# Decoder layer with routed experts: batch 2's output, routing and index writes in another order, sums on GpSimd, 24 products without use

### Which function is being tuned?

```python
x = x + attn(layernorm(x), W_qkv, b_qkv, W_o, b_o)          # softmax over the queries, causal
x = x + cross_attn(layernorm(x), ctx, ctx, Wq, bq, ...)     # softmax over the keys
# experts, on layernorm(x):
scores = einsum('bsd,de->bse', x, Wr) + br
_, topk_idx = top_k(scores, 2)
indicator = one_hot(topk_idx, E).sum(-2)
weights = softmax(where(indicator > 0, scores, -inf))
for i in range(E):
    h = relu(einsum('bsd,dh->bsh', x * indicator[..., i:i+1], W1[i]) + b1[i])
    out = out + (einsum('bsh,hd->bsd', h, W2[i]) + b2[i]) * weights[..., i:i+1]
```

### Which lines change?

The output steps of batch 2 (`oq0` to `wo`), the transposes and router scores of batches 0 and 1 (`NT 0`, `RT 0`) and their places (`PS 0`) come in earlier slots; the part of `places` that the second routing alone uses becomes `carry` (`PX 0`). GpSimd writes three index columns, then norms batch 2, then writes the rest, with two weight steps moved behind the writes. `add_pairs` moves from VectorE to GpSimd, each sum as two instructions. TensorE runs 24 products of 512 bf16 columns ahead of the first sorted rows.

```diff
--- before.py
+++ after.py
@@ -58,6 +58,10 @@
 SEQ = tuple([("S", j) for j in range(NS)] + [("D", e) for e in range(NE)])
 ROUTED = ((0, 2 * TPB), (2 * TPB, ST), (ST, NT))
+FIRST_OUT = 3
+WARM = 24
 TWO_ONES = 1.0 + 0x3F80 / 2.0 ** 23
 SCALE_X = float(DH) ** -0.5
@@ -263,7 +267,7 @@
             sem(n) for n in ("s_tab", "s_init", "s_copied", "s_hot", "s_pos", "s_spare"))
         s_xs, s_xr = sem("s_xs"), [sem(f"s_xr{i}") for i in range(3)]
         s_ovw = [sem(f"s_ovw{i}") for i in range(2)]
-        s_b2T, s_yev = sem("s_b2T"), sem("s_yev")
+        s_b2T, s_yev, s_gate = sem("s_b2T"), sem("s_yev"), sem("s_gate")
         s_rank, s_rank_ev = sem("s_rank"), sem("s_rank_ev")
         s_ys = [sem(f"s_ys{i}") for i in range(2)]
         s_yg, s_sum = [sem(f"s_yg{i}") for i in range(B - 1)], sem("s_sum")
@@ -328,14 +332,17 @@
             units = [("oq0", b - 1), ("oT0", b - 1), ("oq1", b - 1), ("oT1", b - 1), ("wo", b - 1)] if b else \
                 [("V", last, 2), ("V", last, 3), ("Z", last, 2), ("Z", last, 3), ("PJ", last), ("n2T", last), ("q", last)]
             tail = {}
-            for g, unit in zip(((0, 0, 1, 2, 3, 5.5, 6.5), (1.5, 2.5, 3, 4.5, 5.5), (0.5, 1.5, 2, 3, 3.5), (0.5, 1, 1.5, 2, 2.5))[b], units):
+            for g, unit in zip(((0, 0, 1, 2, 3, 5.5, 6.5), (1.5, 2.5, 3, 4.5, 5.5), (0.5, 1.5, 2, 3, 3.5), (-1, 0, 0.5, 1.5, 2))[b], units):
                 tail.setdefault(g, []).append(unit)
             more = {(1, 4): [("WS", 0, 0)], (1, 5): [("WS", 0, 1)], (1, 6): [("WS", 0, 2)],
                     (1, 7): [("WS", 0, 3), ("BT", 0)], (2, 0): [("WS", 0, 4)], (2, 1): [("WS", 0, 5)],
                     (2, 2): [("WS", 0, 6)], (2, 3): [("WS", 0, 7)], (2, 4): [("XC", 0)], (2, 5): [("W2", 0, 0)],
-                    (2, 7): [("W2", 0, 1)], (3, -0.5): [("NT", 0)], (3, 0): [("RT", 0), ("XC", 1)],
-                    (3, 1): [("W2", 0, 2)], (3, 2): [("PS", 0)], (3, 3): [("W2", 0, 3)], (3, 4): [("NT", 1)],
-                    (3, 5): [("RT", 1), ("XC", 2)], (3, 6): [("W2", 0, 4)], (3, 6.5): [("PS", 1)]}
+                    (2, 7): [("W2", 0, 1), ("NT", 0)], (3, 0): [("XC", 1), ("PS", 0)], (3, 1): [("W2", 0, 2)],
+                    (3, 2): [("PX", 0)], (3, 3): [("W2", 0, 3)], (3, 4): [("NT", 1)], (3, 5): [("RT", 1), ("XC", 2)],
+                    (3, 6): [("W2", 0, 4)], (3, 6.5): [("PS", 1)]}
+            if b == last:
+                slots.append([("CO", b - 1, 3), ("RT", 0), ("oq0", b - 1)])
             for g in range(HP):
                 maxima_now, turn = max_plan.get((B + b, g), ([], []))
                 slot = [("CS", b, g, 0)] + tail.get(g - 0.5, []) + more.get((b, g - 0.5), []) + maxima_now[:1] + [("CS", b, g, 1)]
@@ -343,7 +350,7 @@
                     slot += tail.get(g, [])
                 if g in (2, 4, 6):
                     slot += [("CO", b, g // 2 - 1)]
-                if g == 0 and b >= 1:
+                if g == 0 and 1 <= b < last:
                     slot += [("CO", b - 1, 3)]
                 slot += maxima_now[1:2] + turn + (tail.get(g, []) if b else []) + maxima_now[2:] + more.get((b, g), [])
                 slots.append(slot)
@@ -357,11 +364,10 @@
         x_kind = [SEQ[tiles[0]][0] for tiles in x_units]
         slots.append([("CO", last, 3), ("oq0", last), ("oT0", last), ("W2", 0, 5), ("oq1", last), ("oT1", last),
-                      ("wo", last), ("W2", 0, 6), ("OV", 0)])
+                      ("wo", last), ("W2", 0, 6), ("OV", 0), ("WU", 0)])
         beside = {(0, 1, "h"): [("W2", 0, 7)], (2, 0, "h"): [("NT", 2)], (2, 1, "h"): [("RT", 2)],
                   (3, 0, "h"): [("EX", 0)], (3, 1, "h"): [("GS", 0), ("EX", 1)], (4, 0, "h"): [("EX", 2)],
-                  (4, 1, "h"): [("GT", 0)], (5, 1, "h"): [("WT", 0), ("GS", 1)],
-                  (NS + 6, 0, "h"): [("CB", 0)], (NS + 6, 1, "h"): [("CB", 1)], (NS + 7, 0, "h"): [("CB", 2)]}
+                  (4, 1, "h"): [("GT", 0)], (5, 1, "h"): [("WT", 0), ("GS", 1)]}
         y_done = {}
         for i in range(len(SEQ) + 1):
             slot = [("X", x) for x, tiles in enumerate(x_units) if x == i == 0 or x and tiles[0] == i + 1]
@@ -684,6 +690,17 @@
                 pool.wait_ge(s_n3, t + 1) if c == 0 else pool.wait_ge(s_copied, t // TPB + 1)
                 pool.indirect_dma_start(xs, bass.IndirectOffsetOnAxis(pos_i[:, t, c:c + 1], 0),
                                         xrow[:, t, c, :], None).then_inc(s_xs, 16)
+            def add_pairs(b):
+                pool.wait_ge(s_yg[b], 16)
+                pool.wait_ge(s_gate, b // 2 + 1)
+                pool.wait_ge(s_n3, TPB * (b + 1))
+                for c in range(2):
+                    for t in range(TPB * b, TPB * b + TPB):
+                        row = yg[:, 2 * t + c, :]
+                        step(pool.tensor_scalar(row, row, gate[:, 2 + c, t:t + 1], None, ALU.mult))
+                        pool.tensor_tensor(resid[:, t, :], row, resid[:, t, :], ALU.add).then_inc(s_sum, 1)
+                    pool.wait_ge(s_sum, 2 * TPB * b + TPB * (c + 1))
             def collect(j):
@@ -746,16 +763,20 @@
             first_low(6)
             norm_3(1)
             first_low(7)
-            for i in range(4):
-                second_weights(i)
+            second_weights(0)
+            second_weights(1)
             pool.wait_ge(s_init, 16)
-            for t in range(ROUTED[0][1]):
-                for c in range(2):
-                    dispatch(t, c)
+            early = [(t, c) for t in range(*ROUTED[0]) for c in range(2)]
+            for t, c in early[:FIRST_OUT]:
+                dispatch(t, c)
             norm_3(2)
+            for t, c in early[FIRST_OUT:]:
+                dispatch(t, c)
             for t in range(*ROUTED[1]):
                 for c in range(2):
                     dispatch(t, c)
+            second_weights(2)
+            second_weights(3)
             second_weights(4)
             second_weights(5)
             norm_3(3)
@@ -763,6 +784,8 @@
             second_weights(7)
             for j in range(NS):
                 collect(j)
+            for b in range(B - 1):
+                add_pairs(b)
         @block.tensor
         def _(pe):
@@ -1080,6 +1103,12 @@
                             c0 = CAP * n + P * h
                             last = pe.transpose(ps[:, X_BANK, c0:c0 + P], xr[:, 2 * j + h, 0:D], ident[:, :])
                 last.then_inc(s_gt, 1)
+            def warm():
+                pe.wait_ge(s_px, last_in(1, enumerate(score_banks)) + 1)
+                for i in range(WARM):
+                    pe.matmul(ps[:, 1, :], ident_b[:, :], mask[:, :, :], start=True, stop=True)
             def hidden(i, u):
@@ -1176,6 +1205,8 @@
                         rows_in(b)
                     elif kind == "B2":
                         second_bias()
+                    elif kind == "WU":
+                        warm()
                     elif kind == "PS":
                         ranks(b)
                     elif kind in ("NT", "RT", "BT", "WT", "YT", "YO"):
@@ -1602,6 +1633,7 @@
                 step(dve.tensor_scalar(gate[:, 2, ts], gate[:, 1, ts], 1.0, None, ALU.add))
                 step(dve.reciprocal(gate[:, 2, ts], gate[:, 2, ts]))
                 step(dve.tensor_tensor(gate[:, 3, ts], gate[:, 1, ts], gate[:, 2, ts], ALU.mult))
+                dve.sem_inc(s_gate, 1)
             def gates():
@@ -1656,14 +1688,16 @@
                 t0, t1 = ROUTED[g]
                 dve.tensor_scalar(pos_i[:, t0:t1, :].rearrange("p t c -> p (t c)"), slot_f[:, 0:n], -1.0, None,
                                   ALU.add).then_inc(s_pos, 1)
-                if g == 0:
-                    step(dve.tensor_tensor(base[:, :], now, delta, ALU.mult))
-                    step(dve.tensor_tensor(base[:, :], base[:, :], tile0[:, :], ALU.add))
-                    step(dve.tensor_scalar(edge[:, :], now, float(CAP), float(CAP), ALU.mult, ALU.add))
-                    step(dve.tensor_reduce(taken[:, :], now, AX, ALU.add))
-                    step(dve.tensor_scalar(start[:, :], taken[:, :], float(CAP), float(CAP * NE), ALU.mult, ALU.add))
-                    step(dve.tensor_tensor(full[:, :], start[:, :].to_broadcast([P, NE]), edge[:, :], ALU.subtract))
+            def carry():
+                now, delta = over[:, 0, :], shift[:, 0, :]
+                step(dve.tensor_tensor(base[:, :], now, delta, ALU.mult))
+                step(dve.tensor_tensor(base[:, :], base[:, :], tile0[:, :], ALU.add))
+                step(dve.tensor_scalar(edge[:, :], now, float(CAP), float(CAP), ALU.mult, ALU.add))
+                step(dve.tensor_reduce(taken[:, :], now, AX, ALU.add))
+                step(dve.tensor_scalar(start[:, :], taken[:, :], float(CAP), float(CAP * NE), ALU.mult, ALU.add))
+                step(dve.tensor_tensor(full[:, :], start[:, :].to_broadcast([P, NE]), edge[:, :], ALU.subtract))
             def spares():
@@ -1715,15 +1749,6 @@
                 dve.wait_ge(s_n3, NT)
```

(12 more changed lines are left out.)

### Where does the old version spend its time?

The page is one execution under the profiler, slowest core; times in us unless marked ns, Lnnn a source line. Parts: engine busy times, 40 slices in busy tenths (PEclk is TensorE's granted clock), DMA queues, the critical chain, the costliest instruction groups (busy, mean ns, idle before and its releaser), DMA issues.

```text
span 334.9 us, 5929 instructions
## 1 busy us (share of the span) xinstructions
PE 279.0 (83%) x2035; PEld 206.1 (62%) x2035; DVE 197.3 (59%) x471; ACT 184.1 (55%) x513; POOL 136.4 (41%) x188
## 2 busy tenths in 40 slices
PE   5799999999989898978996886804539989988984
PEld 2677777877866675645553343402229989988973
DVE  3768564556297866774674752521453675565564
ACT  1779767378556663654576687503314555544431
POOL 7990460317032004310387854274381346544000
PEclk9999999999999999999998999775957999999999
DMA  8800035511950100010592700010062634500302
GB/s 241 192 1 3 4 46 66 64 15 41 229 116 0 48 2 3 3 33 17 152 251 54 231 0 5 1 40 24 18 178 78 230 116 138 187 18 11 96 0 64
DMA packets 27291, 25.24 MB, mean 75 GB/s; under 512 B 3866, under 2 KB 20332, under 8 KB 27260
## 3 DMA queue, kind: packets, MB, share of 16 engines
q1 hardware_dynamic: 24462, 22.46, 25.7%
q0 software_dynamic: 1216, 1.61, 1.6%
q10 hardware_dynamic: 1584, 0.80, 0.9%
HBM read 12.49 MB, written 4.80 MB: 52 GB/s over the span
## 4 chain that ended last, share of the span: by engine, by line
PE 57%; DVE 18%; issue 9%; DMA 5%; POOL 5%; ACT 3%; SPq 3%; POOLq 0%; ACTq 0%; DVEq 0%
PE ps L873 6%; PE ps L799 5%; PE ps L800 5%; PE ps L801 5%; PE ps L906 5%; PE ps L918 4%; PE ps L951 4%; DVE mneg L1534 3%; PE ps L988 3%; PE ps L1135 3%; POOL xs L685 3%; PE ps L880 2%; SPq L478 2%; PE ps L1137 2%; DVE hid_lo L1705 2%
## 5 line engine op out<-in xcount | busy, mean ns | idle before, releaser
L1254 ACT ACTIVATE p<-ps,negmax 128x256 f32<-128x256 f32 (+1 forms) x128 | 52.7, 426 | 25.2 <-DVE negmax L1505 24.9
L1534 DVE TENSOR_REDUCE mneg<-ps 128x2 f32<-128x512 f32 x64 | 42.5, 684 | 19.7 <-PE ps L951 19.6
L1284 ACT ACTIVATE px<-ps 128x512 f32<-128x512 f32 x64 | 36.2, 599 | 19.1 <-PE ps L973 18.8
L1505 DVE TENSOR_REDUCE negmax<-ps 128x2 f32<-128x512 f32 (+1 forms) x48 | 32.9, 686 | 19.6 <-PE ps L875 12.4
L1705 DVE SCALAR_TENSOR_TENSOR hid_lo<-ps,hid_hi 128x512 fp32r<-128x512 f32 x42 | 28.6, 689 | 25.7 <-ACT hid_hi L1327 25.6
L1327 ACT ACTIVATE hid_hi<-ps 128x512 fp32r<-128x512 f32 x42 | 25.1, 598 | 33.7 <-PE ps L801 33.6
L692 POOL DMA_INDIRECT ys<-yrow,xr x26 | 25.4, 976 | 27.5 <-DVE yrow L1711 21.3
L951 PE MATMUL ps<-k_st,q_mem 128*128 128x256 bf16 x128 | 24.8, 278 | 10.1 <-DVE mneg L1534 7.6
L596 POOL TENSOR_SCALAR tmp<-mv 128x2 f32<-128x2 f32 x8 | 1.8, 230 | 68.7 <-DVE mv L1529 68.5
L1240 ACT CAST t_hi<-ps 128x512 fp32r<-128x512 f32 x32 | 18.8, 592 | 19.5 <-PE ps L801 18.5
L1254 ACT ACTIVATION_READ_ACCUMULATOR p<-ps,negmax 128x1 f32 x128 | 26.6, 208 | 0.0
(11 more groups left out here) (268 smaller groups left out, 761.1 us busy)
## 6 DMA issues: line engine op xcount, KB each, us to landing
ovw<-w_hi SPq DMA_DIRECT2D x10, 256.0 KB, 3.0
ovw<-w_lo SPq DMA_DIRECT2D x10, 256.0 KB, 3.1
w_raw<-in_L_ffn_W SPq DMA_DIRECT2D x2, 1024.0 KB, 8.1
xs<-pad SPq DMA_DIRECT2D x1, 1716.0 KB, 10.3
k_st<-k_part SPq DMA_DIRECT2D x12, 128.0 KB
q_mem<-q_part SPq DMA_DIRECT2D x48, 32.0 KB
w_last<-in_L_ffn_W SPq DMA_DIRECT2D x4, 256.0 KB, 7.3
w_late<-in_L_ffn_W SPq DMA_DIRECT2D x4, 256.0 KB, 5.2
```

The source lines that it names most:

```text
L1254: last = act.activation(dst, bank[:, n * i:n * i + n], ACT.Exp, bias=negmax[:, kt, h:h + 1], accum_out=psums[:, kt, h:h + 1])
L1284: act.activation(px[:, (g // 2) % 2, c0:c0 + 512], ps[:, score_banks[k], :], ACT.Exp, scale=SCALE_X).then_inc(s_px, 1)
L1505: dve.tensor_reduce(dst, ps[:, k % 3, :].rearrange("p (h q) -> p h q", h=n), AX, ALU.max, negate=True).then_inc(s_max, 1)
L1534: dve.tensor_reduce(mneg[:, qt, :].rearrange("p (r g) -> p r g", r=2)[:, :, g], ps[:, max_bank[("MX", b, u)], :].rearrange("p (h k) -> p h ...
```

### What were the times without the change?

| | before |
|---|---|
| median of 3 runs | 336.9 us (336.76 to 337.04) |
| profiled execution | 336.61 us, its span 334.9 us |
| busy: TensorE, VectorE, ScalarE, GpSimd | 279.0, 197.3, 184.1, 136.4 us |
| mean granted TensorE clock | 0.949 |
| low half of the hidden rows, L1705 VectorE | x42, 689 ns each |

### What was predicted before the run?

The prediction took a chain through GpSimd to bound the kernel around the change: eight scatters ahead of batch 2's norm, with TensorE idle. Sum: 336.9 - 11.5 + 1.5 - 1.5 = 325.4 us; predicted 325.3, range 321.5 to 329.5.

### Did it help?

New time over old: 0.9594, so faster.

| | before | after |
|---|---|---|
| median | 336.97 us (336.76 to 337.20, 4 runs) | 323.06 us (322.6 to 324.4, 4 runs) |
| profiled execution, its span | 336.61, 334.9 us | 323.46, 321.4 us |
| ratio, 95% interval | | 0.9594, 0.9562 to 0.9625 |
| busy: TensorE, VectorE, ScalarE, GpSimd | 279.0, 197.3, 184.1, 136.4 us | 283.1, 195.3, 183.7, 149.1 us |

The kernel is 13.9 us faster. The page after, TensorE's busy tenths and its granted clock: the empty slices of TensorE are gone, and its low clock there lasts a shorter time.

A forecast was written before the change was run, and what follows sets the result against it.

The forecast's parts named there:

- The norm's rows 11.5 us earlier: Batch 2's norm after three GpSimd scatters instead of eight: TensorE takes its rows near 219.3 us, 11.5 us earlier.
- Everything up to the sorted rows moves by the same amount: Batch 2's last scatter and sorted rows, after its norm: both move by the same 11.5 us, to about 237 us.
- The 24 products lose 1.5 us: TensorE before the sorted rows: products take about 7.7 us, 3.7 beyond the wait; clock returns 2.2; 1.5 lost.
- The sums leave VectorE for 1.5 us: Kernel's end: gated sums hidden on GpSimd, low-half steps of 1.9 us where products need 1.4; 1.5 us gained.
- The way to slower: Batch 0's routing waits on TensorE and VectorE outputs, norm no earlier, products cost 6 us: 340 us; chance slower 0.04.

### Why the prediction came out nearly right, and where its terms were off

The forecast was 325.3 us; the kernel takes 323.06, against 336.97 before. The main cause is the one forecast: TensorE stood 13.59 us for the norm of batch 2, which GpSimd made only after eight index writes. It now waits 1.38 us and has the rows 10.15 us earlier, counted from batch 1's statistics. With the eight writes put ahead of the norm again, all else as in the changed kernel, it took 331.05 us; with GpSimd's list alone changed, 330.4. Both parts are needed, each is worth about half. That the total came so near is partly luck, as misses of 3.5 us towards faster and 1.7 us towards slower cancel in part.

- *The norm's rows 11.5 us earlier, by 6.3 us of writes, 4 us of earlier indices and 1 us of weight steps.* It was 10.15 in the trace of the changed kernel. The indices came 4.7 us earlier, and the moved weight steps gave 0.5 us and not 1: the first write starts 0.87 us behind the indices instead of 1.40. But then the writes were no longer the limit. GpSimd waited another 1.39 us for batch 2's statistics, since the last output product of batch 2 stood on TensorE behind 16 products of attention weights and values that took 1.94 us at the low clock. This comes and goes. Five traces have the same order up to here. In three the rows come 22.4 us behind batch 1's statistics. In the other two, with the sums on VectorE and with the products left out on the second chip, they come at 21.0 us: the clock was still 1.00 from 208 to 212 us, where the changed kernel had 0.50, the 16 products took 1.23 and 1.17 us, GpSimd waited 0.32 and 0.25 us, and the rows were 11.5 us earlier, as forecast. So this miss goes with the clock of that execution; why the clock falls there in some and not in others is not shown. The two parts alone gave 5.18 and 6.16 us, and their sum of 11.3 is reached only in the two traces at the high clock.
- *Everything up to the sorted rows moves by the same amount.* This step failed, in the good direction. With a wait of 1.38 us the clock was 1.00 in the 8 us after it, and the stage up to batch 3's last output product took 10.62 us (10.63, 10.63, 10.64 and 11.20 in four more traces with a short wait); behind waits of 13.59, 8.32 and 7.30 us it took 12.55, 12.73 and 12.72, with the clock at 0.50 just behind the wait. That gave 1.9 us that the sum did not have. Counted from batch 1's statistics the last index write came 12.1 us earlier.
- *The 24 products lose 1.5 us: 7.7 us long in a wait of 3.95, with 2.2 us given back.* This step failed too. The wait was sized well (3.82 and 4.50 us without the products). The products took 6.2 us from their start to the turn of the rows (6.7 and 6.8 in two more traces), since in this trace the clock was back at its high level 2 us after their start, and held the rows back by 2.4 us and not 3.7. What came back was 3.4 us: 2.2 by the clock, as forecast, and 1.2 because without the products VectorE stands behind GpSimd's four weight steps, a wait that the products cover and that the forecast missed. By the traces they gain 1.0 us. By the times, 324.11 us with and 324.56 without on one chip, no difference is shown in either direction, and this stays open.
- *The sums leave VectorE for 1.5 us.* Right in kind, smaller in size: 1.12 us in the traces. The forecast took three steps of 1.9 us down to 1.4. Two of them fell to 1.4; the middle one is 1.75, as ScalarE stands 1.15 us for TensorE's products there. Put back on VectorE the kernel took 324.33 us, not separable from 323.06.
- *The way to slower*, a routing of batch 0 that waits on the outputs of TensorE and VectorE, did not happen in force: TensorE waits 2.01 and 1.33 us for VectorE in that stretch, against one such wait of 2.21 us before, and the indices came earlier all the same.

Against the forecast the terms are off by -1.35 (rows of batch 2), +1.9 (clock), +1.6 (products: 0.14 gained from the last output product to the third set of sorted rows, instead of 1.5 lost) and -0.4 us (sums). That is 1.8 of the 2.2 us by which the kernel came out below 325.3.

### What carries over to other kernels?

Where an in-order engine stands long for one small result, read the queue of the engine that makes it: work without a near consumer (here five index writes of 1.27 us) can stand behind it. Bring forward its inputs as well, and ask which of them is the limit then: here, in three of five traces, the inputs came last and took 1.3 us of the gain. Count the clock too: a wait cut from 13.6 to 1.4 us was worth 1.9 us more in the stage behind it.

### What did the runs show of the hardware that was not expected?

A VectorE add of eight columns with both inputs in SBUF took 2.46 to 3.56 us in the seven traces in which it met a run of four of GpSimd's 512-column subtractions from SBUF, 4.92 us long (3.05 us in the changed kernel, 3.17 and 3.54 without the products). Each time it ended 0.03 to 0.04 us behind the end of that run; in the kernel before, beside a run of two of 2.50 us, it took 0.66 us and ended just so. A like instruction elsewhere takes 0.17 us. VectorE's operations with one input in PSUM, such as the residual sum of 0.42 us, ran at their usual length beside the same GpSimd run. The Trainium skill, "SBUF — State Buffer", section "SBUF: two separate sides", says that a VectorE instruction with two SBUF inputs and a GpSimd instruction that reads SBUF exclude each other for the whole instruction. By that rule these traces agree, though here the wait lasts to the end of the run of GpSimd instructions and not of one. Not every such pair waited: right behind it VectorE's steps of 40 columns with two SBUF inputs kept their 0.20 us beside a GpSimd step of 0.72 us on two columns.

The changed kernel's ten runs spread from 322.6 to 326.5 us, the profiled execution of 326.36 with a mean granted clock of 0.955 and that of 323.46 with 0.970. With six runs of each, a difference under 1 us could not be shown.
